# First layer of a two-layer cross-attention kernel: the order of SyncE's transfers, the distance of the exponential's scores, and who makes the rests of x and context

## The chip, the cores and the metric

The kernel runs on one core of one Trainium2 chip. The metric is the time of one execution on the device in microseconds (us); the median of three runs is given.

## The reference

The kernel computes two blocks one after the other for a batch of 8. The change lies in the first. With x and ctx of shape (8, 256, 512):

```python
q = einsum('oc,bct->bot', Wq, x)   + bq[None, :, None]
k = einsum('oc,bct->bot', Wk, ctx) + bk[None, :, None]
v = einsum('oc,bct->bot', Wv, ctx) + bv[None, :, None]
q, k, v -> 16 heads of 16 features, 512 positions each
attn = softmax(where(mask, (q * scale) @ k, -inf))      # 8 x 16 x 512 x 512
mean = attn @ v
ex2  = attn @ (v * v)
std  = sqrt(relu(ex2 - mean * mean))
xn   = masked_instance_norm(x)
out  = (xn * std + mean) * mask
```

The second block (self attention, cross attention, a perceptron with GELU, each behind a layer norm) takes this output as its x. Everything is in float32.

## The kernel before, in words

**Windows and steps.** `layer0` cuts the first block into 32 windows, one for each batch and group of four heads (`GROUPS` = 32, `NG` = 4 groups a batch). Each engine walks through the same loop `for w in range(GROUPS + 2)` with eight steps s a window. A step handles one block of 128 query positions for two heads. This document writes "window 5" for w = 5 and "step 2" for s = 2.

**Two passes over the scores.** In step N = 8w + s TensorE makes the scores of group w (line 501), and VectorE reduces them to the negated maximum of each row (`maxima`, line 598). When a group's eight steps are through, VectorE spreads the maxima into `wide` (lines 608 and 610, step 7). TensorE turns them in step 1 of the next window (item "turn", line 492), and ScalarE evicts them into `top` (`take_turn`, line 798). SyncE then writes `top` into rows of q in the ring by four small transfers (`tops_in`, line 366), two for each pair of heads. With these rows in place the turned scores (`turned`, line 510) come out with the maximum taken off, and ScalarE takes the exponential straight from the bank (`exponentials`, line 770). The turned scores of step M = N - LAG are made beside the scores of step N; LAG is 12. So the turned scores of group w - 1 begin in step 4 of window w, and TensorE waits there for all four transfers. One step later `weighted` (line 524) multiplies the exponentials with v, v squared and ones. After each half group ScalarE evicts the result into `v_out` (`take_values`, line 804, steps 0 and 4), and SyncE regroups it by six transfers (`regroup`, lines 295 and 298).

**q and k.** The scores want q and k of a group as rows of a ring of four (`ring`). Each item ("q", m) or ("k", m) is one projection for two groups, m for windows 2m and 2m + 1. TensorE makes it in even windows: q in steps 2 and 3, k in steps 5 and 6 (line 478, three products each of high and low parts from batch 1 on). ScalarE evicts the high part (line 791), VectorE the rest (`rest_of`, line 591). SyncE writes the parts to DRAM (`rows_out`, line 332) and loads them into the ring (`rows_in`, line 357), together with constant rows that stand in DRAM already (`constants_out`, line 304; for k these hold the mask's rows and are written anew for each batch by `far_out`). q's rows go out at the end of the even window. k's go out in the odd window that follows, and the ring loads for the next even window and then for the next odd one come right behind. The second of each pair, k's, first waits until k's rows have landed:

```python
            if w % 2 and ahead < PAIRS:
                rows_out("k", ahead)
                rows_in("q", 2 * ahead)
                rows_in("k", 2 * ahead)
```

**SyncE's queue** is written out by hand and in order: in window w it does `shares_in` (every fourth window), `regroup(2n)`, `tops_in`, `shares_out`, `far_out`, the rows as above, the inputs of a later batch (`load`), `regroup(2n + 1)`, more rows. A wait in it holds back everything behind it. `shares_in` loads the sums of a batch (`z`, line 400), VectorE takes their reciprocals in step 3 (line 655), `shares_out` stores them and loads them back broadcast (line 409).

**High and low parts.** From batch 1 on x and context are split in two. ScalarE makes `x_hi` and `c_hi` in steps 2 and 4 of windows 1, 5, ..., 25. VectorE makes the rests there in steps 4 to 7 (`low_x`, line 579, and `low_context`, line 584, two instructions of 128x512 each). GpSimd has little to do in the first layer: squares of v, and the closing arithmetic of each batch (line 893).

**The head.** SyncE writes the constants for all four ring slots of both q and k, the rows of k and q for the first group, then loads the first slot in two halves (line 348), then the identity matrix `ident` (line 382), v's weights and the second slot's rows. VectorE copies `ident` (line 685) before its first maxima. TensorE fills its idle time up to step 12 with products that nobody reads (`busy`, line 531).

Of the kernel before, what the change touches and what calls it, by code (L numbers as in the profile page):

```python
# [16 lines left out]
NB = 8  # L17
# [67 lines left out]
def layer0(nc, d, g):  # L85
# [3 lines left out]
    LAG = 12  # L89
# [29 lines left out]
    with ExitStack() as ctx:  # L119
# [64 lines left out]
        s_top = sem("top")  # L184
# [95 lines left out]
    def sync(eng, lead):  # L280
# [20 lines left out]
        def constants_out(k, src, done):  # L301

            for i in range(2):
                eng.dma_start(d["rows0"][k].rearrange("s p (i r) t -> i r (s p) t", i=2)[i, CONST:CONST + HD0],
                              src[ROWS * i + CONST:ROWS * i + CONST + HD0, None, :].broadcast_to([HD0, 2 * RING, D]))\
                   .then_inc(done, DMA)

        def far_out(b):

            eng.wait_ge(s_far, b + 1)  # L310
            if b:
                for n in range(max(NG * (b - 1), 1), NG * b):
                    eng.wait_ge(s_ring["k"][n % RING], loads_of(n) * DMA)
                if b == 1:
                    for p in range(2):
                        eng.wait_ge(s_first_in[p], 2 * DMA)
            constants_out(1, far, s_far_out)
# [18 lines left out]
        def constants_written(name, n):  # L336

            if name == "q":
                eng.wait_ge(s_const, 2 * DMA)
            else:  # L340
                eng.wait_ge(s_far_out, 2 * DMA * (n // NG + 1))
# [19 lines left out]
        def tops_in(n):  # L361

            taken(eng, "turn", n)
            for h in range(HG):
                at = ROWS * (h % 2) + CONST + 1
                eng.dma_start(q_rows[at:at + 2, n % RING, h // 2, :].bitcast(F32),  # L366
                              top[2 * h:2 * h + 2, n % 2, :].bitcast(F32)).then_inc(s_top, DMA)
# [7 lines left out]
        constants_out(0, scrap, s_const)  # L375
# [6 lines left out]
        eng.dma_start(ident[:], d["ident"]).then_inc(s_ident, DMA)  # L382
        eng.dma_start(w0[:, :, 2 * S:], d["w0"][:, :, 2 * S:]).then_inc(s_wv, DMA)
        eng.dma_start(bv0[:], d["bv0"]).then_inc(s_wv, DMA)
        rows_out("k", 0, (1,))
        rows_out("q", 0, (1,))
# [25 lines left out]
        for w in range(GROUPS + 3):  # L412
            n, b, ahead = w - 2, w // NG - 1, w // 2 + 1
            if w % NG == 2 and b >= 0:
                shares_in(b)
            if 0 <= n < GROUPS:
                regroup(2 * n)
            if 0 <= w - 1 < GROUPS:
                tops_in(w - 1)
            lead(w, False)  # L420
            if w % NG == 2 and b >= 0:
                shares_out(b)
            if w % NG == 2 and b + 2 < NB:
                far_out(b + 2)
# [4 lines that stand above are left out]
            if w % NG == 3 and b + 3 < NB:  # L429
                made(eng, "v", 2 * (b + 1) + 1)  # L430
                load(b + 3)
            if 0 <= n < GROUPS:
                regroup(2 * n + 1)
            if w % 2 and ahead < PAIRS:
                rows_in("q", 2 * ahead + 1)
                rows_in("k", 2 * ahead + 1)
            if w % 2 == 0 and ahead < PAIRS:
                rows_out("q", ahead)
            if w == GROUPS - 2:
                made(eng, "k", PAIRS - 1)  # L440
                for k in range(3):
                    eng.dma_start(g["w_raw"][:, :, D * k:D * (k + 1)], d["w_self"][:, :, D * k:D * (k + 1)])\
                       .then_inc(s_wself[k], DMA)
            lead(w, True)

    def tensor(eng, lead):
# [91 lines left out]
        for w in range(GROUPS + 2):  # L538
            for s in range(8):
# [10 lines left out]
                if N < LAG:  # L550
                    busy((0, 0, 3, 2, 0, 8, 0, 7, 0, 0, 1, 1)[N], VB, k_rows[:, 0, 0, :])
                if 0 <= M < 8 * GROUPS:
                    if M % 8 == 0:
                        eng.wait_ge(s_top, HG * DMA * (M // 8 + 1))
# [10 lines left out]
    def vector(eng, lead):  # L565
# [9 lines left out]

        def low_x(b, c):

            eng.wait_ge(s_xh, b)
            eng.tensor_tensor(x_lo[:, c, :], X[:, b, c, :], x_hi[:, c, :].bitcast(F32), ALU.subtract).then_inc(s_xl, 1)

        def low_context(b, c):

            eng.wait_ge(s_ch, b)
            eng.tensor_tensor(c_lo[:, c, :], c_in[:, b % 2, c, :], c_hi[:, c, :].bitcast(F32), ALU.subtract)\
               .then_inc(s_cl, 1)
# [47 lines left out]
        def squares_of_x(b, h):  # L633
            if b == 0 and h == 0:
                eng.wait_ge(s_const, 2 * DMA)
# [50 lines left out]
        for w in range(GROUPS + 2):  # L686
            for s in range(8):
# [6 lines left out]
                if w % NG == 1 and w // NG + 1 < NB and s in (4, 5):  # L694
                    low_x(w // NG + 1, s - 4)
                if w % NG == 1 and w // NG + 1 < NB and s in (6, 7):
                    low_context(w // NG + 1, s - 6)
# [67 lines left out]
    def scalar(eng, lead):  # L765
# [7 lines left out]
        def masks(b):  # L773
# [5 lines left out]
            if b:  # L779
                eng.wait_ge(s_far_out, 2 * DMA * b)  # L780
# [13 lines left out]
        def take_turn(n):  # L794
            made(eng, "turn", n)
            if n >= 2:
                eng.wait_ge(s_top, HG * DMA * (n - 1))
# [45 lines left out]
        for w in range(GROUPS + 2):  # L843
            b = w // NG
            for s in range(8):
# [7 lines left out]
                if s in (0, 4) and 0 <= w - 2 < GROUPS:  # L853
# [29 lines left out]
    def gpsimd(eng):  # L883
        def squares(n):
# [3 lines left out]
            eng.tensor_tensor(v[:, :, half, HD0:2 * HD0], vv, vv, ALU.mult).then_inc(s_sq, 1)  # L888

# [31 lines left out]
        for w in range(GROUPS):  # L921
# [9 lines left out]
            if w % NG == 0 and 0 <= b - 2 < LAST - 1:  # L931
                finish_x(b - 2, 0)
                finish_x(b - 2, 1)
            if w % NG == 2 and b < NB:
# [1371 lines left out]
```

## Time and profile before

| | us |
|---|---|
| median of three runs (lowest, highest) | 1814.33 (1808.19, 1818.41) |
| the profiled execution's own time | 1805.06 |
| its span, first to last instruction | 1803.3 |
| first scores, last scores of the first layer (line 501) start at | 26.5, 664.9 |
| mean granted TensorE clock over the span | 0.974 |

The profiled execution took 9.3 us less than the median of the three runs, and less than the lowest of them. Durations in this document come from the profiled one. All instants are counted from the span's start. In the rows PE is TensorE's matmuls, PEld its weight loads, DVE VectorE, ACT ScalarE, POOL GpSimd, SP SyncE; a name with q is an engine's sequencer, which waits and issues transfers. A timeline row gives the start, the duration, engine, line, operation, what it writes and reads, how many are merged, and in brackets the engine's idle time before it and what ended that; a merged row's duration runs from the first start to the last end.

### The profile page before, as it was taken

What the parts mean: (1) busy time and instruction counts of PE and PEld (TensorE: products, weight loads), DVE (VectorE), ACT (ScalarE), POOL (GpSimd) and SP (SyncE); (2) the same over time, 40 slices, a digit from 0 to 9 for tenths busy, and PEclk for the clock granted to TensorE, in tenths of its full rate; (3) what the DMA queues carried; (4) which work ended last, traced back from release to release, by engine and by line L of the source; (5) the groups of instructions that cost most, each with busy time, mean ns of one, the idle gap of its engine ahead of it and who ended that gap; (6) DMA issues with size and microseconds to landing.
All of it is one profiled execution on the core that took longest, in us unless ns stands there. A gap on an engine that the chain in (4) does not pass through costs nothing.

```text
span 1803.3 us, 30832 instructions
## 1 busy us (share of the span) xinstructions
PE 1657.7 (92%) x10589; PEld 1124.1 (62%) x10589; DVE 1279.9 (71%) x2758; ACT 1065.6 (59%) x2351; POOL 342.6 (19%) x435
## 2 busy tenths in 40 slices
PE   6988888898888888899999989999999899999999
PEld 3333333333333334788878877888888788888888
DVE  2766867777777765798999889999999763232322
ACT  1556666666665565777877878888878752121111
POOL 0001111302111123232232222233322130000000
PEclk8999999999999999899999999999999899999999
DMA  5444453444444332233223434333333340000000
GB/s 181 138 137 136 143 153 96 144 119 137 122 125 140 112 123 69 84 74 81 69 68 102 113 87 124 89 89 89 92 93 83 88 129 13 1 24 1 24 17 19
DMA packets 108891, 167.97 MB, mean 93 GB/s; under 512 B 23616, under 2 KB 39360, under 8 KB 108608
## 3 DMA queue, kind: packets, MB, share of 16 engines
q1 hardware_dynamic: 96720, 140.74, 27.4%
q0 software_dynamic: 9472, 20.99, 4.6%
q10 hardware_dynamic: 2544, 4.26, 0.8%
q8 instruction: 86, 1.41, 0.3%
q14 instruction: 69, 0.57, 0.1%
HBM read 72.06 MB, written 34.60 MB: 59 GB/s over the span
## 4 chain that ended last, share of the span: by engine, by line
PE 53%; DVE 21%; SPq 8%; issue 7%; ACT 6%; DMA 4%; POOL 0%; ACTq 0%; DVEq 0%; POOLq 0%
PE ps L524 9%; PE ps L1928 9%; PE ps L1902 7%; PE ps L1251 4%; DVE at_t L1380 4%; DVE at_t L1385 4%; PE ps L1261 4%; PE ps L501 4%; SPq L298 3%; PE ps L510 3%; PE ps L1200 2%; PE ps L1907 2%; PE ps L478 2%; DMA ring<-top 2%; SPq L366 2%
## 5 line engine op out<-in xcount | busy, mean ns | idle before, releaser
L598 DVE TENSOR_REDUCE nmax<-ps 128x2 f32<-128x1024 f32 x256 | 310.9, 1222 | 159.6 <-PE ps L501 158.2
L770 ACT ACTIVATE prob<-ps 128x1024 f32<-128x1024 f32 x256 | 262.0, 1024 | 203.6 <-PE ps L510 198.7
L1588 ACT ACTIVATE at_prob<-at_t,at_nmax 128x256 f32<-128x256 f32 x512 | 256.5, 505 | 83.6 <-DVE at_nmax L1385 71.4
L524 PE MATMUL ps<-prob,v 128*64 128x512 f32 x1024 | 289.6, 644 | 4.0
L1385 DVE CUSTOM_DVE_ANT_0 at_t<-at_t,at_off 128x256 f32<-128x256 f32 x512 | 232.3, 490 | 8.8
L2087 DVE CAST mlp_h_hi<-mlp_h 128x512 fp32r<-128x512 f32 x64 | 28.4, 444 | 213.0 <-ACT mlp_h L1999 180.0
L1746 POOL TENSOR_TENSOR at_low<-at_low,at_high 128x512 fp32r<-128x512 f32 x64 | 87.2, 1362 | 471.6 <-DVE at_high L1414 471.6
L501 PEld LDWEIGHTS ps<-ring 64*128 64x128 f32 x512 | 49.6, 190 | 190.9 <-issue 149.4
L501 PE MATMUL ps<-ring 64*128 64x512 f32 x512 | 132.1, 513 | 35.2 <-issue 21.1
L1999 ACT ACTIVATE mlp_h<-ps,b 128x512 f32<-128x512 f32 x48 | 33.1, 690 | 218.3 <-PE ps L1902 218.3
L1200 PE MATMUL ps<-ident,at_prob 128*128 128x128 f32 x1024 | 157.3, 276 | 0.0
L510 PE MATMUL ps<-ring 64*128 64x512 f32 x512 | 109.6, 422 | 41.2 <-DMA ring<-top 38.3
L1189 PE MATMUL ps<-at_k_stack,at_q_stack 96*128 96x256 f32 x512 | 118.3, 314 | 27.4 <-ACT at_prob L1588 25.4
L1380 DVE SCALAR_TENSOR_TENSOR at_t<-ps,mask_self 128x512 f32<-128x512 f32 x192 | 131.2, 683 | 15.8 <-PE ps L1189 15.4
L1200 PEld LDWEIGHTS ps<-ident,at_prob 128*128 128x128 f32 x1024 | 121.6, 142 | 0.2 <-issue 0.2
L1703 ACT ACTIVATE at_probT<-ps 128x512 f32<-128x512 f32 x192 | 112.3, 585 | 11.5 <-PE ps L1200 11.3
L1189 PEld LDWEIGHTS ps<-at_k_stack,at_q_stack 96*128 96x128 f32 x512 | 82.3, 193 | 57.0 <-ACT at_prob L1588 47.7
L524 PEld LDWEIGHTS ps<-prob,v 128*64 128x64 f32 x1024 | 53.5, 139 | 94.1 <-issue 93.6
L1251 PE MATMUL ps<-at_x_hi,w_lo 128*128 128x256 f32 x352 | 99.4, 282 | 0.0
L1588 ACT ACTIVATION_READ_ACCUMULATOR at_prob<-at_t,at_nmax 128x1 f32 x512 | 98.6, 193 | 0.0
L888 POOL TENSOR_TENSOR v<-v 128x512 f32<-128x512 f32 x16 | 16.6, 1040 | 364.3 <-DVE v L619 364.3
L510 PEld LDWEIGHTS ps<-ring 64*128 64x128 f32 x512 | 50.5, 193 | 54.8 <-DMA ring<-top 44.6
(215 smaller groups left out, 3850.4 us busy)
## 6 DMA issues: line engine op xcount, KB each, us to landing
ring<-rows SPq DMA_DIRECT2D x62, 512.0 KB, 4.8
rows<-shares_of SPq DMA_DIRECT2D x90, 256.0 KB
at_k_stack<-at_high SPq DMA_DIRECT2D x256, 64.0 KB, 2.5
at_q_stack<-at_high SPq DMA_DIRECT2D x128, 64.0 KB, 2.7
at_q_stack<-at_high POOLq DMA_DIRECT2D x128, 64.0 KB, 2.5
at_q_stack<-at_low SPq DMA_DIRECT2D x128, 64.0 KB, 2.1
at_k_stack<-at_low POOLq DMA_DIRECT2D x128, 64.0 KB, 2.3
c_in<-in_ctx SPq DMA_DIRECT2D x8, 512.0 KB, 4.6
```

The source lines that it names most:

```text
L501: mm = eng.matmul(ps[:, SC + 2 * (N % 2) + i, :], q_rows[r, n % RING, p, P * j:P * (j + 1)], k_rows[r, n % RING, p, :], start=True, stop=True)
L510: mm = eng.matmul(ps[:, ST + i, :], k_rows[r, n % RING, p, P * c:P * (c + 1)], q_rows[r, n % RING, p, :], start=True, stop=True)
L524: mm = eng.matmul(ps[2 * QD * k:2 * QD * (k + 1), VB, :], v[:, c, HG * G + 2 * p + k, :], prob[:, M % PROBS, k, :], start=(c == 0), stop=( ...
L598: eng.tensor_reduce(nmax[:, n % 2, j, 2 * p:2 * p + 2], ps[:, at:at + 2, :], AX, ALU.max, negate=True).then_inc(s_max, 1)
L770: eng.activation(prob[:, M % PROBS, :, :], ps[:, ST:ST + 2, :], ACT.Exp, scale=float(HD0) ** -0.5).then_inc(s_exp, 1)
L1189: mm = eng.matmul(ps[:, SC + p, S * i:S * (i + 1)], q[:, P * j:P * (j + 1)], k, start=True, stop=True)
L1200: mm = eng.transpose(ps[:, PT + m % 2, P * k:P * (k + 1)], prob[:, m % 2, i, P * c:P * (c + 1)], ident[:])
L1251: mm = eng.matmul(out, w[a][:, c, col], src[z_][:, c, :], start=(c == 0 and k == 0), stop=(c == DC - 1 and k == 2))
L1380: eng.scalar_tensor_tensor(out=t[:, i, :, :], in0=ps[:, SC + i, :].rearrange("p (h k) -> p h k", h=2), scalar=-SCALE, in1=masks[mask_of(ru ...
L1385: ins = eng.tensor_tensor_reduce(t[:, i, k, :], t[:, i, k, :], off[:, j, :], 1.0, NEVER, ALU.add, ALU.min, nmax[:, m % 4, k:k + 1])
L1588: ins = eng.activation(prob[:, m % 2, i, :], t[:, p, i, :], ACT.Exp, scale=-1.0, bias=nmax[:, m % 4, i:i + 1], accum_out=z[:, T % 2, j, 2 ...
L1928: mm = eng.matmul(ps[:, YB + SB * j + s, :], x[:, n % RING, i, P * s:P * (s + 1)], w2(w, share), start=(fresh and k == 0), stop=(final and ...
```

## The change

- In SyncE's loop `tops_in(w - 1)` moves ahead of `shares_in` and of `regroup(2n)`.
- The semaphore of `tops_in` becomes two, one for each pair of heads. TensorE waits for a pair's two transfers before that pair's first turned scores (steps 0 and 4 of a group) instead of for all four before step 0.
- `LAG` becomes 13, and `take_values` moves from steps 0 and 4 to 1 and 5.
- `low_x` and `low_context` move word for word from VectorE's to GpSimd's program.
- In the head the constants are first written for slot 0 alone; those for slots 1 to 3 go out behind the first ring loads, then the second group's rows, v's weights and bias, and `ident` last.

```diff
-    LAG = 12
+    LAG = 13
...
-        def constants_out(k, src, done):
+        def constants_out(k, src, done, first, last):
 
             for i in range(2):
-                eng.dma_start(d["rows0"][k].rearrange("s p (i r) t -> i r (s p) t", i=2)[i, CONST:CONST + HD0],
-                              src[ROWS * i + CONST:ROWS * i + CONST + HD0, None, :].broadcast_to([HD0, 2 * RING, D]))\
-                   .then_inc(done, DMA)
+                eng.dma_start(d["rows0"][k, first:last].rearrange("s p (i r) t -> i r (s p) t", i=2)[i, CONST:CONST + HD0],
+                              src[ROWS * i + CONST:ROWS * i + CONST + HD0, None, :]
+                              .broadcast_to([HD0, 2 * (last - first), D])).then_inc(done, DMA)
...
-            constants_out(1, far, s_far_out)
+            constants_out(1, far, s_far_out, 0, RING if b else 1)
...
             for h in range(HG):
                 at = ROWS * (h % 2) + CONST + 1
                 eng.dma_start(q_rows[at:at + 2, n % RING, h // 2, :].bitcast(F32),
-                              top[2 * h:2 * h + 2, n % 2, :].bitcast(F32)).then_inc(s_top, DMA)
+                              top[2 * h:2 * h + 2, n % 2, :].bitcast(F32)).then_inc(s_top[h // 2], DMA)
...
-        constants_out(0, scrap, s_const)
+        constants_out(0, scrap, s_const, 0, 1)
         far_out(0)
         rows_out("k", 0, (0,))
         rows_out("q", 0, (0,))
         for p in range(2):
             first_rows_in("k", p)
             first_rows_in("q", p)
-        eng.dma_start(ident[:], d["ident"]).then_inc(s_ident, DMA)
+        constants_out(0, scrap, s_const, 1, RING)
+        constants_out(1, far, s_far_out, 1, RING)
+        rows_out("k", 0, (1,))
+        rows_out("q", 0, (1,))
         eng.dma_start(w0[:, :, 2 * S:], d["w0"][:, :, 2 * S:]).then_inc(s_wv, DMA)
         eng.dma_start(bv0[:], d["bv0"]).then_inc(s_wv, DMA)
-        rows_out("k", 0, (1,))
-        rows_out("q", 0, (1,))
+        eng.dma_start(ident[:], d["ident"]).then_inc(s_ident, DMA)
...
         for w in range(GROUPS + 3):
             n, b, ahead = w - 2, w // NG - 1, w // 2 + 1
+            if 0 <= w - 1 < GROUPS:
+                tops_in(w - 1)
             if w % NG == 2 and b >= 0:
                 shares_in(b)
             if 0 <= n < GROUPS:
                 regroup(2 * n)
-            if 0 <= w - 1 < GROUPS:
-                tops_in(w - 1)
...
-                if N < LAG:
+                if N < 12:
                     busy((0, 0, 3, 2, 0, 8, 0, 7, 0, 0, 1, 1)[N], VB, k_rows[:, 0, 0, :])
                 if 0 <= M < 8 * GROUPS:
-                    if M % 8 == 0:
-                        eng.wait_ge(s_top, HG * DMA * (M // 8 + 1))
+                    if M % 4 == 0:
+                        eng.wait_ge(s_top[M % 8 // 4], 2 * DMA * (M // 8 + 1))
...
-                if w % NG == 1 and w // NG + 1 < NB and s in (4, 5):
-                    low_x(w // NG + 1, s - 4)
-                if w % NG == 1 and w // NG + 1 < NB and s in (6, 7):
-                    low_context(w // NG + 1, s - 6)
...
-                if s in (0, 4) and 0 <= w - 2 < GROUPS:
+                if s in (1, 5) and 0 <= w - 2 < GROUPS:
                     take_values(2 * (w - 2) + s // 4)
...
+            if w % NG == 1 and b + 1 < NB:
+                for c in range(SB):
+                    low_x(b + 1, c)
+                for c in range(SB):
+                    low_context(b + 1, c)
             if w % NG == 2 and b < NB:
                 squares(2 * b + 1)
```

## Rows read from the trace of the kernel before

**Rows 1.** The page, part 1: busy us (share of the span) xinstructions, by engine
```profile
PE 1657.7 (92%) x10589; PEld 1124.1 (62%) x10589; DVE 1279.9 (71%) x2758; ACT 1065.6 (59%) x2351; POOL 342.6 (19%) x435
```

**Rows 2.** Waits of TensorE to 720 us: in total, times, longest
```profile
PE ps L510 <- DMA ring<-top: 38.3, 20, 3.9
PE ps L501 <- issue: 21.1, 14, 2.4
```

**Rows 3.** Stretches (us, then busy us by engine): window 5; 3, 5, 9, ..., 29 summed
```profile
121.14:141.34 20.20, 16.67 (x86) 6.85 (x85) 14.26 (x19) 13.08 (x16) 0.50 (x1) 1.00 0.45 135
...
sum 163.39, PE 135.37 PEld 54.93 DVE 130.27 ACT 98.64 POOL 4.36; mean PE 16.92 PEld 6.87 DVE 16.28 ACT 12.33 POOL 0.55
```

**Rows 4.** Timeline of window 5: start, us, engine, line, work, [idle before]
```profile
123.55 0.22 SPq L295 DMA_DIRECT2D sums<-v_out  x1
...
125.33 0.59 ACT L798 ACTIVATE top<-ps 8x512 fp32r<-8x512 f32 x1 [0.73 <-PE ps L492]
...
126.70 2.46 SPq L366 DMA_DIRECT2D ring<-top  x4
...
129.33 2.00 SPq L332 DMA_DIRECT2D rows<-shares_of  x3
...
130.31 0.49 PE L510 MATMUL ps<-ring 64*128 64x512 f32 x2 [1.24 <-DMA ring<-top]
...
131.50 6.37 SPq L357 DMA_DIRECT2D ring<-rows  x2
...
141.34 0.50 PE L501 MATMUL ps<-ring 64*128 64x512 f32 x2 [1.81 <-issue]
```

**Rows 5.** Ring load issued between 137 and 138 us (line 357)
```profile
DMA to landing us min/median/max: 3.8/3.8/3.8
```

**Rows 6.** Waits of SyncE's queue, 83 to 660 us
```profile
SPq L356 <- DMA rows<-shares_of: 65.7, 14, 5.0
```

**Rows 7.** Timeline of window 15
```profile
333.98 0.49 PE L510 MATMUL ps<-ring 64*128 64x512 f32 x2 [3.89 <-DMA ring<-top]
...
335.14 6.60 SPq L357 DMA_DIRECT2D ring<-rows  x2
...
345.24 0.50 PE L501 MATMUL ps<-ring 64*128 64x512 f32 x2 [1.19 <-issue]
```

**Rows 8.** Stretches, windows 10 and 14 (the granted clock is PEclk, third from last)
```profile
221.70:240.95 19.25, 19.16 (x80) 6.82 (x80) 11.26 (x11) 11.16 (x13) 1.98 (x3) 0.91 0.47 126
304.30:322.16 17.86, 17.69 (x81) 6.61 (x81) 11.65 (x11) 11.17 (x13) 2.35 (x3) 1.00 0.51 136
```

**Rows 9.** Timeline of window 14
```profile
305.47 0.34 SPq L400 DMA_DIRECT2D z<-sums  x1
...
312.63 0.54 DVE L655 RECIPROCAL z<-z 128x64 f32<-128x64 f32 x1
...
315.21 0.74 DVE L591 SCALAR_TENSOR_TENSOR shares_of<-ps,b,shares_of 128x512 fp32r<-128x512 f32 x1
...
317.02 0.50 PE L478 MATMUL ps<-c_hi,w_hi 128*128 128x512 f32 x1
```

**Rows 10.** Line 400, z's load, all eight
```profile
DMA to landing us min/median/max: 2.0/4.4/4.4
```

**Rows 11.** Timeline of window 31
```profile
657.34 0.50 PE L510 MATMUL ps<-ring 64*128 64x512 f32 x2 [3.04 <-DMA ring<-top]
```

**Rows 12.** Timeline of the head
```profile
11.34 6.87 SPq L332 DMA_DIRECT2D rows<-shares_of  x6
...
24.96 0.42 SPq L382 DMA_DIRECT2D ident<-in_ident  x1
...
28.47 0.23 DVE L685 CAST ident_r<-ident 128x128 fp32r<-128x128 f32 x1 [16.08 <-DMA ident<-in_ident]
```

**Rows 13.** Groups of instructions, 100 to 660 us: count, busy us, mean ns, idle before
```profile
L893 POOL TENSOR_TENSOR std_a<-second,std_a 128x512 f32<-128x512 f32 x14 | 20.1, 1458 | 32.4 <-ACT std_a L823 32.4
...
L579 DVE TENSOR_TENSOR x_lo<-X,x_hi 128x512 fp32r<-128x512 f32 x12 | 8.2, 681 | 0.0
```

More of the change, by code:

```diff
@@ L183, in layer0 @@
         s_out = {name: sem("rows_" + name) for name in "qk"}
-        s_top = sem("top")
+        s_top = [sem(f"top{p}") for p in range(2)]
         s_ring = {name: [sem(f"ring_{name}{k}") for k in range(RING)] for name in "qk"}
@@ L338, in constants_written @@
             if name == "q":
-                eng.wait_ge(s_const, 2 * DMA)
+                eng.wait_ge(s_const, 2 * DMA * (2 if n else 1))
             else:
-                eng.wait_ge(s_far_out, 2 * DMA * (n // NG + 1))
+                eng.wait_ge(s_far_out, 2 * DMA * (n // NG + (2 if n else 1)))
         def first_rows_in(name, p):
@@ L574, in low_weights @@
                               ALU.subtract).then_inc(s_wl, 1)
[L576 to L585, printed above, removed]
         def rest_of(name, m):
@@ L634, in squares_of_x @@
             if b == 0 and h == 0:
-                eng.wait_ge(s_const, 2 * DMA)
+                eng.wait_ge(s_const, 4 * DMA)
             eng.tensor_tensor_reduce(scrap[:], X[:, b, h, :], X[:, b, h, :], 1.0, 0.0,
@@ L779, in masks @@
             if b:
-                eng.wait_ge(s_far_out, 2 * DMA * b)
+                eng.wait_ge(s_far_out, 2 * DMA * (b + 1))
             eng.wait_ge(s_mask, b + 1)
@@ L796, in take_turn @@
             if n >= 2:
-                eng.wait_ge(s_top, HG * DMA * (n - 1))
+                for p in range(2):
+                    eng.wait_ge(s_top[p], 2 * DMA * (n - 1))
             eng.activation(top[0:2 * HG, n % 2, :], ps[0:2 * HG, MB, :], ACT.Copy).then_inc(s_free, 1)
@@ L888, in squares, with low_x, low_context @@
             eng.tensor_tensor(v[:, :, half, HD0:2 * HD0], vv, vv, ALU.mult).then_inc(s_sq, 1)
+        def low_x(b, c):
+            eng.wait_ge(s_xh, b)
+            eng.tensor_tensor(x_lo[:, c, :], X[:, b, c, :], x_hi[:, c, :].bitcast(F32), ALU.subtract).then_inc(s_xl, 1)
+        def low_context(b, c):
+            eng.wait_ge(s_ch, b)
+            eng.tensor_tensor(c_lo[:, c, :], c_in[:, b % 2, c, :], c_hi[:, c, :].bitcast(F32), ALU.subtract)\
+               .then_inc(s_cl, 1)
         def by_halves(out, a, b, op):
```

## The prediction

> **What bounds the kernel now.** The first layer takes some 640 of the span's 1803 us, from the first scores at 26 us to the last at 665, and the whole change lies in it. I read the page, then the waits, then one window at a time. The page [rows 1] shows TensorE busy for 92% of the span; VectorE and GpSimd have room. I call a pass of the outer loop window w (eight steps). TensorE is busy for 17.7 of 17.86 us in even window 14 [rows 8] but 16.7 of 20.20 us in odd window 5 [rows 3]. So even windows stand at their work, and the idle time is in the odd ones.
>
> The waits name two causes. One is the arrival of the maxima (`ring<-top`), which the turned scores need: 38.3 us of TensorE's idle time in 20 waits [rows 2]. The other has no name: 14 times the scores wait on "issue", 21.1 us [rows 2]. Fourteen is also the number of odd windows from 3 to 29, and of SyncE's waits in front of `rows_in` [rows 6]. Window 5 shows what it is [rows 4]. SyncE issues the six regroup transfers from 123.55, the four of the maxima 126.70 to 129.16, the k rows from 129.33, then the q ring load, then waits until the k rows have landed; its second ring load starts at 137.87 - 0.39 = 137.48 and lands 3.8 us later [rows 5], at 141.3. TensorE starts window 6 at 141.34. Window 15 is the same: second ring load at 335.14 + 6.60 - 0.39 = 341.35, so landed near 345.2, and the next window starts at 345.24 [rows 7]. So **an odd window's length is SyncE's chain and not TensorE's work**: start of `rows_out("k")` plus 12.0 us (129.33 to 141.34; in the slowest, 15, 12.3). Window 15's wait of 3.89 us for the maxima [rows 7] lies inside that length. Take it away and TensorE waits at the end instead.
>
> **The change, part by part.** The sum is made against the profiled execution, 1805.1 us; the median of the runs is 1814.3, so my forecast is that median plus the difference.
>
> *Maxima first in odd windows 3, 5, 9, ..., 29 (eight).* Now regrouping starts 2.41 us into the window (123.55 - 121.14), and the maxima follow without a wait, since `top` was ready at 125.33 + 0.59 = 125.92, or 4.78 [rows 4]. After the change SyncE waits for `top` with the regrouping and the k rows queued behind it: 4.8, plus 2.46 for four maxima, plus 3.2 for six regroup transfers (123.55 to 126.70) gives 10.5 to 10.6 for the k rows, against 129.33 - 121.14 = 8.19. That is +2.4 us, and nothing covers it, because TensorE already waits for this chain's end. The eight windows sum to 163.4 us now [rows 3]. Two of them (13 and 25, at 20.9 and 21.0) start the k rows 0.4 later, so they lose 2.0: 6 x 2.4 + 2 x 2.0 = **+18**.
>
> *The same in windows 7, 11, ..., 27 (six).* Here SyncE comes late from the window before, and the k rows start at 10.7 (2.2 us before 335.14, for a window that began at 322.16 [rows 7]). The new chain also gives 10.6 if SyncE is free at 4.8. It is later by what the shares lose (below), and issues stretch behind a backlog: **+2**, between 0 and 7.
>
> *Waits for the maxima that vanish*, with one step more of delay and half of the maxima needed four steps later. `top` lands by about 4.8 + 2.5 + 1.7 = 9.0 (126.70 + 2.46 to 130.31 is 1.2 us, so this is generous), and the turned scores now ask near 9.3. All 14 odd windows above give back nothing for it. Only window 31, which loads no rows, does; its wait is 3.04 us [rows 11], though it sits behind other traffic: **-3**.
>
> *The clock.* TensorE's idle time in an odd window, now in two or three pieces, becomes one of about 22.6 - 16.7 = 6 us at the end. Window 10, behind such an end, had a granted clock of 0.91 and took 19.25 us; window 14, at 1.00, took 17.86 [rows 8]: 1.4 us. Of the fourteen even windows behind such an end three are like window 10 now (10, 18, 22); eleven more can become so. Part of the half-clock stretch (1.2 of 2.4 GHz) will lie inside the longer gap, so I take 0.9 each: **+10**, bounds 0 and 15. The Trainium skill, "TensorE: Matmul & The Clock Gate", section "HAM oscillation — how this bites in real kernels", says that a transfer wait in every tile makes every tile's start cold. By that rule each of the eleven pays the whole 1.4, the term is 15 and the sum +38; without it the term is 0 and the sum +23. Window 10's row agrees with the rule; window 14's, behind an end of the same kind, does not.
>
> *Shares behind the maxima in windows 6, 10, ..., 26.* z's load goes from 1.17 into the window (305.47 [rows 9], the window's start being 304.30) to about 7.3. It took 4.4 us in most of its eight runs and 2.0 in the quickest [rows 10], so it lands at 9.3 to 11.7, and VectorE, which now reads z at 8.3, waits 1.0 to 3.4. Behind it stand the fifth maxima and the rest of q, on which k's item waits; that item starts 1.07 us after the rest's end (315.95 to 317.02 [rows 9]). Near 2.0 this costs nothing, near 4.4 some 1.6 each. The two ring loads just ahead of z will have landed, so I take the low value: **+1**, bounds 0 and 10.
>
> *Rests of x and context to GpSimd.* 28 instructions of 0.68 leave VectorE [rows 13], 2.7 us in each of windows 1, 5, ..., 25. GpSimd's slowest two-input operation of this size took 1.46 there, so at most 5.9 us, in windows like 5 where it has 0.50 us busy [rows 3]. Its inputs come in steps 2 and 4, the first reader in step 2 of the next window. VectorE is busy for 16.3 us of 20.4 in the mean of the eight windows and isn't what ends them. **0**; bounds 0 and, should it have held the last maxima of a window back, -5.
>
> *The head.* Constants for slot 0 alone make the first writes smaller: six row issues took 6.87 us there [rows 12], where three took 2.00 in window 5. With 0.5 to 0.6 each the first ring load lands 4 us earlier. But `ident` moves behind ten more issues and VectorE copies it ahead of its first maximum. Now it is issued at 24.96 and used at 28.47 [rows 12]. Then: start of the new block 21, four constants 2 to 3 us, six rows 3.5 to 6.9, two small ones 1.2, landing 3.5, so 31 to 35.6, against 28.47. Scores 2 follow from it: **+4**, bounds -2 and +9.
>
> *One step more of delay* is one more short step at the end, and less work in window 1: **+1**. `take_values` moves with it and costs 0.
>
> Sum: 18 + 2 - 3 + 10 + 1 + 0 + 4 + 1 = +33 us: 1805 becomes 1838, the median 1847. I count 0.5%, 9 us, as about what a measurement of this kernel can tell from no change. The terms' bounds, all at once, reach from +6 to +58.
>
> **The rivals.** *The maxima are the real bound* (the other side: faster). The 38.3 us go and nothing comes in their place: 1814 - 38 = 1776. For it speaks the longest wait's name. Against it speak the fourteen unnamed waits that end within 0.1 us of a landing. It decides only if the k rows' chain of 12.0 us gets shorter by more than 2.4 plus the stall, because fewer transfers stand in its way; neither window 5 nor 15 shows a chain under 12.0. Chance 0.07.
>
> *It comes out even.* The landing of the k rows (a wait of up to 5.0 us, 65.7 in all [rows 6]) shrinks by about what the new order costs, and the clock doesn't fall more often: 1814 +- 9. Chance 0.12.
>
> *The order alone costs.* Clock and head come out at nothing: 18 + 2 - 3 = +17, 1831. Chance 0.16.
>
> *The forecast*, 1836 to 1862. Chance 0.58.
>
> *z becomes a new stall too.* Six windows x 1.6, and SyncE comes up to 2.4 us later into windows 7, 11, ...: 33 + 10 + 7 = +50, 1864. Chance 0.07.
>
> **How the numbers follow.** The range 1818 to 1864 leaves out the fast rival, half of the even one and the far end of the last. Faster by over 0.5%: 0.07; within: 0.12; slower: 0.81.
>
> **What would show it.** No `ring<-top` wait of TensorE between 80 and 640 us; "issue" waits before the scores near 6 us each in place of 1.5, 14 of them; windows 5, 9, 17 at 22.6 in place of 20.2 and windows 7, 11 unchanged within 1; even windows at 19 with a granted clock near 0.9 at their start; `ident_r` after 31 us. If windows 5 and 9 stay at 20.2 or fall to 17, my chain is wrong, and with it the forecast.

## The result and the profile after

| | before | after |
|---|---|---|
| median of four runs (lowest, highest), us | 1814.62 (1808.19, 1818.41) | 1872.84 (1871.53, 1874.59) |
| ratio of the times, 95% interval | | 1.0325 [1.0294, 1.0356] |
| profiled execution, us | 1805.06 | 1872.58 |
| its span, us | 1803.3 | 1870.8 |
| mean granted TensorE clock | 0.974 | 0.951 |

The kernel became 3.25% slower. The forecast had the direction (1847, chance of slower 0.81), but the range ended at 1864, 9 us short. Part 1 of the page, against [rows 1], shows TensorE doing the same work in more time, and 28 instructions gone from VectorE to GpSimd:

```profile
PE 1669.7 (89%) x10589; PEld 1128.3 (60%) x10589; DVE 1261.9 (67%) x2730; ACT 1063.9 (57%) x2351; POOL 378.9 (20%) x463
```

The waits of TensorE up to 790 us, which is as far as the first layer now reaches (in total, times, longest), against [rows 2]:

```profile
PE ps L503 <- issue: 93.8, 14, 7.2
PE ps L503 <- DVE nmax L589: 22.0, 10, 16.7
PE ps L480 <- DVE shares_of L582: 10.8, 6, 1.8
PE ps L503 <- DMA ring<-rows: 7.3, 1, 7.3
PE ps L512 <- DMA ring<-top: 5.8, 5, 1.5
```

The wait that the change aims at, `ring<-top`, went from 38.3 us to 5.8. The unnamed wait of the scores at an odd window's end went from 21.1 to 93.8, still 14 times: 6.7 us each in place of 1.5. A new one of 16.7 stands in the head.

**Where the 67.5 us are.** This table is worked out from the starts of the first scores of each window; all its numbers are lengths in us in the two profiled executions. Their difference is 9 us more than that of the medians, 58.2: the profiled execution before was a quick one, with a granted clock of 0.974 where 21 others of that kernel, timed beside the experiments, show 0.967 to 0.973. "Eight" are windows 3, 5, 9, ..., 29, "six" are 7, 11, ..., 27, "even" are 4, 6, ..., 30.

| | window 1 starts | 1 and 2 | eight | six | even (14) | 31 | all the rest | span |
|---|---|---|---|---|---|---|---|---|
| before | 48.60 | 34.52 | 163.39 | 136.14 | 263.01 | 19.19 | 1138.5 | 1803.3 |
| after | 60.28 | 34.22 | 183.76 | 148.11 | 287.25 | 18.38 | 1138.8 | 1870.8 |
| difference | +11.7 | -0.3 | +20.4 | +12.0 | +24.2 | -0.8 | +0.3 | +67.5 |

The timeline of windows 5 and 6 (from 137.23) has the whole chain; it answers to [rows 4]:

```profile
141.31 0.59 ACT L786 ACTIVATE top<-ps 8x512 fp32r<-8x512 f32 x1
...
141.92 2.50 SPq L366 DMA_DIRECT2D ring<-top  x4
...
144.03 2.50 POOL L881 TENSOR_TENSOR x_lo<-X,x_hi 128x512 fp32r<-128x512 f32 x2 [31.53 <-ACT x_hi L798]
144.47 0.41 SPq L295 DMA_DIRECT2D sums<-v_out  x1
...
147.91 2.06 SPq L332 DMA_DIRECT2D rows<-shares_of  x3
...
150.13 6.41 SPq L357 DMA_DIRECT2D ring<-rows  x2
...
160.19 0.80 PE L503 MATMUL ps<-ring 64*128 64x512 f32 x2 [6.53 <-issue]
```

SyncE sits idle until `top` is ready at 141.90, then issues the maxima, then the regrouping, then the k rows at 147.91. That is 10.68 us into the window, against 8.19 before; the scores of window 6 start 12.28 us after it. TensorE waits for nothing in the middle of this window any more, and its idle time stands in one piece of 6.53 us at the end. (Windows 7, 11, ..., 23 keep a wait for the maxima of 0.5 to 1.5 us each: the 5.8 us above.)

What that piece costs next is in the granted clock. These are the stretches of window 5, of even window 10 and of even window 14 (length, busy us by engine, then granted clock, DMA share, GB/s); [rows 3, 8] are the same windows before:

```profile
137.23:160.19 22.96, 16.39 (x87) 6.90 (x86) 12.44 (x15) 12.97 (x16) 6.07 (x5) 0.92 0.42 126
...
249.75:269.99 20.24, 20.24 (x80) 7.13 (x80) 10.82 (x10) 11.14 (x13) 0.00 (x0) 0.86 0.35 98
339.29:359.12 19.83, 19.83 (x81) 7.13 (x81) 10.77 (x10) 11.15 (x13) 0.00 (x0) 0.87 0.36 101
```

Window 14 has TensorE busy all its length, now 19.83 us for the work that took 17.86 at a clock of 1.00. In each of the 14 even windows behind such a gap the first step takes 3.06 us (3.05 to 3.06; 1.67 before): the part before the clock is back from its lower level, 1.2 GHz, to 2.4. Before, three of them (10, 18 and 22) had a slow first step, of 2.56 to 2.73 us.

In the six windows 7, 11, ... the k rows start later still. The timeline of window 7 (from 179.22):

```profile
182.61 2.03 SPq L332 DMA_DIRECT2D rows<-shares_of  x3
...
183.32 0.59 ACT L786 ACTIVATE top<-ps 8x512 fp32r<-8x512 f32 x1
...
184.68 3.24 SPq L366 DMA_DIRECT2D ring<-top  x4
...
187.97 0.41 SPq L295 DMA_DIRECT2D sums<-v_out  x1
...
191.40 2.06 SPq L332 DMA_DIRECT2D rows<-shares_of  x3
...
204.15 0.80 PE L503 MATMUL ps<-ring 64*128 64x512 f32 x2 [7.15 <-issue]
```

SyncE is still at work for the window before when `top` is ready at 183.91 (the q rows of line 332 end at 184.64), and the k rows go out 12.2 us into the window (11.8 to 13.2 in the six), against 10.7 in such windows before (10.4 to 10.8). In the head the timeline reads, against [rows 12]:

```profile
23.77 3.10 SPq L304 DMA_DIRECT2D rows<-far  x2
...
26.97 6.12 SPq L332 DMA_DIRECT2D rows<-shares_of  x6
33.13 0.97 SPq L386 DMA_DIRECT2D w<-in_w  x1
34.14 1.15 SPq L387 DMA_DIRECT2D bv<-in_bv  x1
35.34 1.48 SPq L388 DMA_DIRECT2D ident<-in_ident  x1
...
40.74 0.23 DVE L676 CAST ident_r<-ident 128x128 fp32r<-128x128 f32 x1 [28.25 <-DMA ident<-in_ident]
...
42.16 0.80 PE L503 MATMUL ps<-ring 64*128 64x512 f32 x2 [16.70 <-DVE nmax L589]
```

The twelve issues ahead of `ident` took 12.5 us (22.84 to 35.34), and it was 5.4 us on its way. VectorE copies it ahead of its first maximum, so the third pair of scores waits 16.7 us. The first scores themselves came 2.2 us earlier, at 24.25.

### The profile page after: what moved, and what is told of

It is laid out like the page before. It is cut to its first block, busy times and chain, and to the rows that moved or that the text cites. A ratio compares the mean times of both kernels' runs of the same rounds, so it can differ in the third digit from the quotient of the medians.

```text
span 1870.8 us, 30868 instructions
## 1 busy us (share of the span) xinstructions
PE 1669.7 (89%) x10589; PEld 1128.3 (60%) x10589; DVE 1261.9 (67%) x2730; ACT 1063.9 (57%) x2351; POOL 378.9 (20%) x463
## 4 chain that ended last, share of the span: by engine, by line
PE 44%; DVE 20%; SPq 14%; DMA 9%; issue 8%; ACT 4%; POOL 1%; ACTq 0%; DVEq 0%; POOLq 0%
PE ps L1932 8%; PE ps L1906 7%; PE ps L526 6%; DMA ring<-rows 6%; SPq L298 4%; DVE at_t L1384 4%; PE ps L1255 4%; DVE at_t L1389 4%; PE ps L1265 3%; SPq L366 3%; PE ps L503 3%; SPq L332 2%; PE ps L1204 2%; PE ps L1911 2%; PE ps L512 2%
## 5 line engine op out<-in xcount | busy, mean ns | idle before, releaser
L526 PE MATMUL ps<-prob,v 128*64 128x512 f32 x1024 | 297.1, 660 | 1.0
L503 PE MATMUL ps<-ring 64*128 64x512 f32 x512 | 137.6, 534 | 123.2 <-issue 93.8
L503 PEld LDWEIGHTS ps<-ring 64*128 64x128 f32 x512 | 51.5, 197 | 280.4 <-issue 202.0
L1384 DVE SCALAR_TENSOR_TENSOR at_t<-ps,mask_self 128x512 f32<-128x512 f32 x192 | 131.2, 683 | 20.0 <-PE ps L1193 19.7
L512 PE MATMUL ps<-ring 64*128 64x512 f32 x512 | 113.6, 436 | 8.5 <-DMA ring<-top 5.8
L1217 PE MATMUL ps<-at_probT,at_v 128*32 128x128 f32 x2048 | 83.8, 282 | 0.4 <-ACT at_probT L1707 0.4
L1932 PE MATMUL ps<-mlp_w_hi,mlp_h_hi 128*128 128x512 f32 x256 | 80.0, 394 | 2.8 <-POOL mlp_w_lo L2055 1.5
```

Source lines behind the costliest of these rows:

```text
L503: mm = eng.matmul(ps[:, SC + 2 * (N % 2) + i, :], q_rows[r, n % RING, p, P * j:P * (j + 1)], k_rows[r, n % RING, p, :], start=True, stop=True)
L512: mm = eng.matmul(ps[:, ST + i, :], k_rows[r, n % RING, p, P * c:P * (c + 1)], q_rows[r, n % RING, p, :], start=True, stop=True)
L526: mm = eng.matmul(ps[2 * QD * k:2 * QD * (k + 1), VB, :], v[:, c, HG * G + 2 * p + k, :], prob[:, M % PROBS, k, :], start=(c == 0), stop=( ...
L1384: eng.scalar_tensor_tensor(out=t[:, i, :, :], in0=ps[:, SC + i, :].rearrange("p (h k) -> p h k", h=2), scalar=-SCALE, in1=masks[mask_of(ru ...
L1932: mm = eng.matmul(ps[:, YB + SB * j + s, :], x[:, n % RING, i, P * s:P * (s + 1)], w2(w, share), start=(fresh and k == 0), stop=(final and ...
```

## Experiments

All runs were timed in three rounds beside the kernel before; ratios are against that. All compute the whole of the reference; one adds products that nobody reads.

**One part at a time.** First `tops_in` alone moves in the kernel before:

```diff
+            if 0 <= w - 1 < GROUPS:
+                tops_in(w - 1)
             if w % NG == 2 and b >= 0:
                 shares_in(b)
             if 0 <= n < GROUPS:
                 regroup(2 * n)
-            if 0 <= w - 1 < GROUPS:
-                tops_in(w - 1)
```

> The kernel before, with tops_in moved ahead of shares_in and regroup(2n) in SyncE's loop and nothing else: delay 12, one semaphore for all four transfers, rests on VectorE, old head. Theory A (SyncE's chain through the k rows, and the clock behind the longer gap): it carries all of the loss but the head's, so 1815 + 57 - 1 = about 1868 to 1873 us; windows 5, 9, 17 last 22.9 us, windows 7, 11, 15 last 24.4 to 24.9, even windows start at half clock. Theory B (the loss comes from the delay of 13, or from VectorE and GpSimd sharing memory paths, and the order is neutral or a gain): 1800 to 1825 us.

Measured: 1861.72 us, 1.0262 [1.023, 1.0295]. Windows 5, 9, 17 take 23.1, 22.9, 23.4, windows 7, 11, 15 take 24.3, 23.7, 24.3. Order alone, with no other part of the change, brings 49 of the 58 us. It is 6 us short of the expectation; windows 8, 16 and 20 still have a first step of 1.67 us. The converse is the changed kernel with SyncE's old order:

```diff
-            if 0 <= w - 1 < GROUPS:
-                tops_in(w - 1)
             if w % NG == 2 and b >= 0:
                 shares_in(b)
             if 0 <= n < GROUPS:
                 regroup(2 * n)
+            if 0 <= w - 1 < GROUPS:
+                tops_in(w - 1)
```

> The changed kernel with the old order in SyncE's loop (shares_in, regroup(2n), tops_in), all else as changed. Theory A: odd windows are back at 20.2 and 22.7 us, z's load and the clock with them; with the maxima needed one step later no wait for them is left, but TensorE then waits at the end instead, so the loop is as before: 1815 + 12 (head) = 1827, at most 1830. Theory B: the loss stays with the delay or with GpSimd: 1850 or more.

Measured: 1866.22, 1.0289 [1.0262, 1.0315]. The expectation missed by 39 us. The timeline of its window 5 (from 136.07) has the reason:

```profile
139.58 0.60 ACT L792 ACTIVATE v_out<-ps 128x512 f32<-128x512 f32 x1
...
140.20 0.22 SPq L295 DMA_DIRECT2D sums<-v_out  x1
...
143.35 2.46 SPq L366 DMA_DIRECT2D ring<-top  x4
145.98 1.98 SPq L332 DMA_DIRECT2D rows<-shares_of  x3
...
158.34 0.79 PE L503 MATMUL ps<-ring 64*128 64x512 f32 x2 [5.62 <-issue]
```

With the longer delay `take_values` stands one step later, so `v_out` is ready at 140.18, and the regrouping, now again at the head of the queue, starts 4.13 us into the window; it was 2.41 [rows 4]. The k rows start at 9.91, 1.72 later than before. So there is a second way into the same chain. The kernel before with the delay's part alone (`LAG` 13, `take_values` at steps 1 and 5, the wait for pairs) tests that:

```diff
-    LAG = 12
+    LAG = 13
...
-                if s in (0, 4) and 0 <= w - 2 < GROUPS:
+                if s in (1, 5) and 0 <= w - 2 < GROUPS:
```

> The kernel before with the delay of 13, take_values one step later and the maxima waited for by pairs, and nothing else. Theory A, as e3 corrected it (regrouping starts at 4.13 in place of 2.41 us because v_out is evicted a step later, the k rows start at 9.9 in place of 8.2, and the one long gap drops the clock 14 times): windows 5, 9, 17 last 22.1 us, even windows start at half clock, time 1812 + 42 = 1854 (e3 less the head's 12). If GpSimd's rests or something else of e3 cost it, this is 1815 to 1825.

Measured: 1853.21, 1.022 [1.0173, 1.0266], as expected. Windows 5, 9, 17 take 21.9 to 22.2. In the eight windows the two causes don't add, since SyncE goes on from whichever of `v_out` and `top` comes later; in the six they do in part. In the table's columns for the eight, the six and the even windows:

| | eight | six | even | together, against before |
|---|---|---|---|---|
| order alone | 184.97 | 143.66 | 286.78 | +52.9 |
| delay alone | 177.44 | 145.32 | 288.25 | +48.5 |
| the change | 183.76 | 148.11 | 287.25 | +56.6 |

**The clock.** To show the even windows' share as one of the clock, TensorE is kept at work while it waits at the end of an odd window, with 20 products on data it already has; nobody reads them:

```diff
+                    if N >= 2:
+                        eng.wait_ge(s_max, N - 1)
+                    if w >= 4 and w % 2 == 0 and s == 0:
+                        busy(20, SC + 2 * (N % 2), k_rows[:, (w - 1) % RING, 0, :])
                     if w and s == 0:
                         landed(eng, w)
-                    if N >= 2:
-                        eng.wait_ge(s_max, N - 1)
                     scores(N)
```

> The changed kernel with 20 products that nobody reads (about 0.25 us each, 5 us) at the end of each odd window from 3 on, put ahead of the wait for the ring's rows; nothing else changes and no result depends on them. Theory A: the clock is granted in full at the start of the 14 even windows, whose first two steps then take 1.7 and 2.4 us in place of 3.06 and 2.3 to 3.5, so 14 x 1.4 to 2.1 = 20 to 29 us less: 1844 to 1853. Theory B (the slow first steps come from late maxima or late rows, not from the clock): unchanged at 1873 or slower by what the products disturb.

Measured: 1853.15, 1.0215 [1.0184, 1.0247], 19.7 us below the changed kernel. Its window 5 and window 14:

```profile
137.48:160.52 23.04, 21.16 (x107) 10.57 (x106) 12.43 (x15) 12.97 (x16) 6.08 (x5) 1.00 0.42 126
335.74:353.38 17.64, 17.64 (x80) 6.63 (x80) 10.82 (x10) 11.16 (x13) 0.00 (x0) 1.00 0.40 114
```

The odd window is as long as it was, 23.04 us; the even one is down from 19.83 to 17.64, with the clock at 1.00. All even windows sum to 266.8 in place of 287.3. So at least 20 of the 58 us are the clock's. Eight of the 14 even windows still have a slow stretch (in window 6 the first two steps take 2.78 and 2.70 us, where 1.67 and 2.30 is quick), 12 us together. Counted in the same way, as an estimate from the first, second and seventh steps against quick ones, the slow clock takes 33 us of the even windows of the changed kernel, and took 5 in the profiled execution before. The rest of the loss is the odd windows and the head.

Where the slow stretch falls matters too. Before, window 15 had one in its middle, behind its wait of 3.89 us for the maxima [rows 7]:

```profile
322.16:345.24 23.08, 17.92 (x87) 6.98 (x86) 15.73 (x21) 14.75 (x17) 7.04 (x6) 0.93 0.46 137
```

TensorE was busy for 17.92 us there, and is for 16.39 in window 15 of the changed kernel. That cost nothing, since SyncE's chain was longer, and window 16 began with a quick first step. At the start of an even window, where TensorE has next to no idle time, the same stretch adds to the length.

**The head.** `ident` goes out first behind the first ring loads in the changed kernel:

```diff
+        eng.dma_start(ident[:], d["ident"]).then_inc(s_ident, DMA)
         constants_out(0, scrap, s_const, 1, RING)
...
-        eng.dma_start(ident[:], d["ident"]).then_inc(s_ident, DMA)
```

> The changed kernel with ident's load issued first behind the first ring loads, ahead of the constants for slots 1 to 3. Theory A: the wait for ident behind ten issues cost the head 12 us and early constants are worth 2, so window 1 starts at 46 to 47 us in place of 60.3 and the time is 1873 - 13 = 1860. Theory B (the head is held by the second group's rows, which also go out late behind the constants): window 1 starts at 55 us or later, time 1868 or more.

Measured: 1864.14, 1.0272 [1.0244, 1.0299]. Its head's timeline:

```profile
22.57 0.42 SPq L382 DMA_DIRECT2D ident<-in_ident  x1
...
25.52 0.23 DVE L676 CAST ident_r<-ident 128x128 fp32r<-128x128 f32 x1 [13.15 <-DMA ident<-in_ident]
...
27.11 6.68 SPq L332 DMA_DIRECT2D rows<-shares_of  x6
...
40.91 3.78 PE L489 MATMUL ps<-w,c_in 128*128 128x128 f32 x16 [6.96 <-DVE shares_of L582]
```

Window 1 starts at 52.22 in place of 60.28: 8.1 of the head's 11.7 us are `ident`'s place. The expectation (46 to 47) missed the other part: the second group's rows stand behind the constants, and step 4 has a wait of 7 us in it.

**z's place.** `shares_in` goes ahead of `tops_in` again, and the rest of the new order stays:

```diff
-            if 0 <= w - 1 < GROUPS:
-                tops_in(w - 1)
             if w % NG == 2 and b >= 0:
                 shares_in(b)
+            if 0 <= w - 1 < GROUPS:
+                tops_in(w - 1)
```

> The changed kernel with shares_in put back ahead of tops_in. Theory A (windows 7, 11, ... grew to 24.0 to 25.4 us because z's load and all that hangs on it, shares, far rows, second regrouping and q's rows, reach SyncE later in the window before): z is loaded 1 to 2 us into windows 6, 10, ..., SyncE is free some 3 us earlier, and windows 7, 11, ... last 23.0 to 23.7: 1873 - 6 x 1.1 = 1866, with windows 6, 10, ... as they are. Theory B (the cold start of the window before delays SyncE, whatever z does): windows 7, 11, ... stay at 24.0 to 25.4, 1873.

Measured: 1870.35, 1.0296 [1.0274, 1.0318], which can't be told from the change's ratio. The six windows sum to 144.8 us in place of 148.1, the even ones to 289.5 in place of 287.3. So z's place is 3.3 of the 12 us that the six windows lost, less than its theory asked for. Nor is it the slow start of the window before: with the gaps filled (above) the six stay at 148.5, window 11 alone at 26.8. z's load in the changed kernel (us to landing), against [rows 10]:

```profile
DMA to landing us min/median/max: 1.6/1.8/1.9
```

The same line where the shares go first again:

```profile
DMA to landing us min/median/max: 1.9/4.3/4.4
```

So z is quick where no ring load was issued just ahead of it, as the prediction took it. VectorE does wait for it now, 4.4 us in six windows, and no wait of TensorE for this shows.

**The chain itself.** If an odd window's length is the start of the k rows plus 12.3 us, the cure is to put them first. In the changed kernel:

```diff
+            if w % 2 and ahead < PAIRS:
+                rows_out("k", ahead)
             if 0 <= w - 1 < GROUPS:
                 tops_in(w - 1)
...
-                rows_out("k", ahead)
```

> The changed kernel, with rows_out("k") of an odd window moved to the head of SyncE's pass, ahead of the maxima, shares and regrouping; the two ring loads stay behind regroup(2n). Theory A (an odd window is as long as SyncE's chain from the k rows' issue to their ring load's landing): the rows go out 1.6 to 3.7 us into windows 3, 5, 9 in place of 10.7, the second ring load is issued when q's load and the regrouping are through, near 13, and lands near 16.8, so these windows last 16.5 to 17.5 us in place of 23; windows 7, 11, 15 come to 18 to 20 in place of 24.5; the gap is then so short that the clock stays up in most even windows: 1873 - 48 - 30 - 20 = 1775, at most 1790. Theory B (landing itself, behind whatever traffic, or VectorE sets the length): 1850 or more.

Measured: 1797.94, 0.9904 [0.9867, 0.994], 75 us below the changed kernel and 16 below the one before. Its window 5, its even window 14 and its window 9 (16.71 us, TensorE busy for 16.40 of it):

```profile
131.94:150.19 18.25, 16.55 (x86) 6.86 (x85) 12.14 (x15) 13.18 (x16) 5.80 (x5) 1.00 0.52 169
307.89:325.52 17.63, 17.63 (x80) 6.63 (x81) 12.05 (x13) 11.14 (x13) 1.04 (x1) 1.00 0.38 107
212.30:229.01 16.71, 16.40 (x86) 6.89 (x85) 14.46 (x21) 13.08 (x16) 5.02 (x4) 1.00 0.53 163
```

The eight windows fell from 183.8 us to 140.0, and the even ones came back to full clock without filling. That is the chain shown: nothing but the place of one call differs. It was expected near 1775, though; the six windows fell only from 148.1 to 143.1, and the timeline of window 7 (from 167.82) says why:

```profile
171.21 6.46 SPq L332 DMA_DIRECT2D rows<-shares_of  x6
177.72 1.28 SPq L366 DMA_DIRECT2D ring<-top  x1
...
182.62 0.80 PE L513 MATMUL ps<-ring 64*128 64x512 f32 x2 [5.30 <-DMA ring<-top]
```

There q's rows are late and k's follow at once, six issues of 1.1 us, and the maxima go out 9.9 us into the window. The same move in the kernel before, with its delay of 12, asks whether the delay matters once the chain is short:

```diff
+            if w % 2 and ahead < PAIRS:
+                rows_out("k", ahead)
             if w % NG == 2 and b >= 0:
                 shares_in(b)
...
-                rows_out("k", ahead)
```

> The kernel before, with the same move of rows_out("k") and nothing else: delay 12, regroup(2n) ahead of the maxima. The maxima then go out 7 to 9.5 us into an odd window and land near 10.6 while the turned scores ask near 7.8, so their wait of 3 us or more is now on the path: windows 5, 9, 17 last 19 to 20 us in place of 20.2, windows 7, 11, 15 21 to 22 in place of 22.7: 1790 to 1808. If the wait for the maxima never mattered, 1770.

Measured: 1848.23, 1.0184 [1.0144, 1.0223], slower than before, where 1790 to 1808 was expected. Its waits of TensorE, 80 to 660 us:

```profile
PE ps L511 <- DMA ring<-top: 70.1, 14, 7.7
```

The wait for the maxima nearly doubled (36.3 us in this stretch before), and no window ends with an unnamed wait any more: the maxima now decide in all 14. The version above has in addition the delay of 13 with its waits for pairs, the maxima ahead of the regrouping, the changed head and GpSimd's part, and is 50 us faster (1848.2 to 1797.9), though its window 1 starts 9.2 us later. So the delay and the order of the maxima, which each only cost where the k rows go last, are together worth 50 us or more where they go first. Which of the two gives how much wasn't tried.

**A better version.** Next, the maxima go first in windows 1, 3, 7, 11, ... and the k rows in 5, 9, 13, ...; then the same with a new head (`ident`, the second group's rows, v's weights, and the constants for slots 1 to 3 last); then that with `low_x` and `low_context` back on VectorE. The new head was also tried on the version with k rows first throughout.

```diff
-            if w % 2 and ahead < PAIRS:
+            if w % NG == 1 and w > 1 and ahead < PAIRS:
                 rows_out("k", ahead)
             if 0 <= w - 1 < GROUPS:
                 tops_in(w - 1)
+            if w % 2 and not (w % NG == 1 and w > 1) and ahead < PAIRS:
+                rows_out("k", ahead)
```

> The kernel of e5, but in windows 3, 7, 11, ... and 1 the maxima go out ahead of the k rows (SyncE reaches these windows late, top is ready by then); in 5, 9, ... the k rows stay first. Theory A: in windows 7, 11, ... the maxima go out 5.3 to 8 us in and land near 9.7, so e5's wait for them (6.4 us) is gone; the k rows go out 8 to 10, land near 15, and the ring load at 19: these windows last 19 to 20 us in place of 24: 1798 - 6 x 4.5 - 2 = 1769. If another load takes the chain's place, 1785 to 1795.

Measured: 1797.19, 0.9905 [0.9873, 0.9938], where 1769 was expected: no gain. The six windows fell by 10 to 133.1 us, but now their ends wait for the chain again, 2.2 to 5.1 us at a time, the clock falls, and the even windows rose by 16 to 275.6 (in the profiled execution, 1807.05, which is 10 us above the other three; so the usual rise may be smaller).

```diff
-        constants_out(0, scrap, s_const, 1, RING)
-        constants_out(1, far, s_far_out, 1, RING)
+        eng.dma_start(ident[:], d["ident"]).then_inc(s_ident, DMA)
         rows_out("k", 0, (1,))
         rows_out("q", 0, (1,))
...
-        eng.dma_start(ident[:], d["ident"]).then_inc(s_ident, DMA)
+        constants_out(0, scrap, s_const, 1, RING)
+        constants_out(1, far, s_far_out, 1, RING)
```

> The kernel of e5 with another order in the head behind the first ring loads: ident, the second group's rows, v's weights and bias, and then the constants of slots 1 to 3. Ident lands near 25.5 us, and the rows, no longer behind 768 KB of constants, near 32 in place of 38: window 1 starts at 44 to 46 us in place of 60.3, so 14 to 16 us less than e5.

Measured, with k rows first throughout: 1792.01, 0.9873 [0.984, 0.9907], 6 us below the version with the old head where 14 to 16 were expected. Window 1 starts 11.9 us earlier (59.48 to 47.55), but takes 20.42 in place of 16.55: its maxima, behind the k rows, are late.

> The kernel of e10 with the head of e7. In e7 this head brought window 1's start from 59.5 to 47.6 us, and window 1 gave 4 us of it back in a wait for the maxima behind the k rows; here the maxima go first there, so it is worth 8 to 12: 1757 to 1762.

Measured, with the maxima in turn: 1780.96, 0.9805 [0.9779, 0.983], the fastest, 34 us under the kernel before and 92 under the changed one. The new head gave 16 us where 8 to 12 were expected; the 1757 to 1762 stood on an expectation for the maxima in turn that had itself missed by 28. Window 1 starts at 46.52 and takes 16.80. Part 1 of its page:

```profile
PE 1655.7 (93%) x10589; PEld 1126.3 (63%) x10589; DVE 1260.7 (71%) x2730; ACT 1064.9 (60%) x2351; POOL 378.9 (21%) x463
```

The rests on VectorE again:

```diff
+                if w % NG == 1 and w // NG + 1 < NB and s in (4, 5):
+                    low_x(w // NG + 1, s - 4)
+                if w % NG == 1 and w // NG + 1 < NB and s in (6, 7):
+                    low_context(w // NG + 1, s - 6)
...
-            if w % NG == 1 and b + 1 < NB:
-                for c in range(SB):
-                    low_x(b + 1, c)
-                for c in range(SB):
-                    low_context(b + 1, c)
```

> The kernel of e11 with low_x and low_context back on VectorE (steps 4 to 7), nothing on GpSimd. In the kernel before, windows 9, 13, ... were as long as SyncE's chain whatever VectorE did. With them at 16.5 us VectorE's 17.3 us of work no longer fit, so they last 18 to 20 us and the time is 8 to 20 us above e11. If GpSimd's share is worth nothing even then, the same as e11.

Measured: 1784.84, 0.9823 [0.9802, 0.9844]. The intervals overlap, though the four times of this version (1782.92 to 1785.5) and of the last (1779.86 to 1783.32) hardly do: some 4 us, where 8 to 20 were expected. The mechanism expected for it did not show: windows 9 and 13 take 16.41 and 16.95 us, against 16.55 and 16.43 with GpSimd. In the profiled executions the even windows are the longer ones, 275.5 us in place of 268.7; why is not shown.

## Why the prediction was right in sign and too small

- **The chain and the eight windows: right.** +18 was predicted, +20.4 came. The k rows start at 10.68 where 10.5 to 10.6 was worked out, and the scores 12.3 later. Putting the k rows first shows the chain: the eight windows fell by 43.8 us.
- **The clock: right mechanism, wrong size.** This is the first failed step, "I take 0.9 each: +10, bounds 0 and 15". The gap of 6 us was foreseen, but I let part of the slow stretch vanish into it. Part of it does lie there, but the stretch is longer than window 10's was. As an estimate from the mean clocks, window 14 now has 5.2 us at half clock behind its gap (0.87 over 19.83 us), and window 5 has 3.7 us of it in the gap itself (0.92 over 22.96); window 10 before had 3.5 in all (0.91 over 19.25). So each of the 14 windows starts at half clock, its first step costs 1.4 more, and more is lost in the second (3.13 us in window 14, 2.41 before). The even windows grew by 24 us, and filling the gaps gave 20 back and left 12. The Trainium skill, "TensorE: Matmul & The Clock Gate", section "HAM oscillation — how this bites in real kernels", says that a transfer wait in every tile makes every tile start cold. The trace after agrees in all 14 windows, behind gaps of 6.3 to 7.2 us. Before, the gaps were 0.8 to 2.4 us, and among them the length did not decide: windows 10, 18 and 22 had a slow first step behind 1.8 to 2.0 us, windows 4 and 30 had none behind 2.3 and 2.4.
- **The six windows: the step "The new chain also gives 10.6 if SyncE is free at 4.8" failed.** It isn't free: it issues q's rows until 5.4, and the k rows go out at 12.2. +2 (0 to 7) was predicted, +12.0 came. My own row of window 15 had SyncE late; I moved work ahead of a queue that already had a backlog and counted the moved work once. Order alone makes 7.5 of the 12 and delay alone 9.2; z's place makes 3.3. Why q's rows come so late is otherwise open.
- **The head: the step "so 31 to 35.6, against 28.47" failed.** +4 (-2 to 9) against +11.7. The issues took 12.5 us where 6.7 to 11.1 was counted, the block began 1.8 later, and the landing took 5.4 where 3.5 was counted. `ident`'s place alone is 8 us.
- **"`take_values` moves with it and costs 0" was wrong, and hidden.** The delay of 13 with `take_values` a step later, alone, starts the k rows 1.72 us later in window 5 (1.2 to 2.1 later in the 14 odd windows), worth 39 us with its clock. It didn't show in the sum, because the new order delays the same chain by more.
- **The vanished maxima waits:** right that they give back nothing in 14 windows; window 31 gave 0.8 of the 3.
- **z: right that it lands quickly.** It took 1.6 to 1.9 us, and VectorE waits 0.7 us in the mean of six windows, near the 1.0 of the low value. Its place costs at most the 2.5 us between the two medians.
- **GpSimd's part: right at 0.** The changed kernel with SyncE's old order and the delay alone differ by the head and GpSimd's part: 13 us, of which 9.5 lie ahead of window 1 and 2.5 in window 31; windows 1 to 30 together differ by 1.4. In the fastest version it may be worth 4 us, by a way that is not shown.
- **The rival "the maxima are the real bound"** had its condition right: it decides once the k rows' chain is shorter. With the k rows first, it did, and what relieved it were the delay and the earlier maxima that this change also brings, the two not tried apart.
- **The bounds.** The terms' bounds as stated add up to +9 and +57, not to +6 and +58. The profiled difference of 67.5 lies outside either, the medians' 58.2 at their edge: the six windows (+12.0) and the head (+11.7) went over their own upper bounds of 7 and 9, the clock over its 15.

What stays open: why issues on SyncE stretch (below), and whether the first layer has an order in which neither chain waits. The six windows of the fastest version still end with it: window 7 takes 21.35 us, window 9 takes 16.55. No run took z or the regrouping off SyncE's queue.

## What to carry to other kernels

The longest named wait lay inside a window whose length another chain set, so removing it only moved the idle time to the window's end. Find which transfer's issue fixes the length, and put that one first in its in-order queue; then see which wait takes over, and give that one more lead. And waits gathered into one long one, just ahead of a stretch in which TensorE has no idle time, can cost a second time, in TensorE's clock: here at least a third of the loss.

## What the runs showed that was not expected

- Issues on SyncE are no constant. The regrouping's transfer of `second` (line 298) takes 0.59 us in window 5, but 1.96 at 178.83 just before window 7, where shares, constants and q's rows are also under way. Two constants for slots 1 to 3 take 3.10 us in the head. No run tells what they wait for.
- The same load of z lands after 1.8 us or after 4.3 (medians), depending on whether ring loads were issued just ahead of it.
- The longer delay alone costs 39 us; together with the earlier maxima it is worth 50 or more once one call in SyncE's queue has moved.
